# Splitting the last feed-forward weights on GpSimd instead of VectorE, in a four-layer conv and attention kernel

### What is the reference?

```python
x = _L0_conv_ref(x, ...)      # non-local conv block, 8 x 64 x 16 x 16
x = _L1_conv_ref(x, ...)      # binary-weight 3x3 and 1x1 convs
t = _to_tokens(x)             # 8 x 256 tokens of 64 channels
t = t + _L2_attn_ref(_ln_t(t), ...)   # 8 heads
t = t + _L2_ffn_ref(_ln_t(t), ...)    # 8 experts, top 2, gelu
t = t + _L3_attn_ref(_ln_t(t), ...)   # wavelet attention
t = t + _L3_ffn_ref(_ln_t(t), ...)    # 16 experts, top 2
x = _from_tokens(t, x)

def _L3_ffn_ref(x, gate_w, gate_b, w1, w2, w3):
    ...
    h1 = jnp.einsum('bsd,edh->bseh', x, w1)
    h2 = jnp.einsum('bsd,edh->bseh', x, w2)
    hidden = jax.nn.silu(h1) * h2
    expert_out = jnp.einsum('bseh,eho->bseo', hidden, w3)
    return jnp.einsum('bseo,bse->bso', expert_out, dispatch)
```

### What does the change do?

`split_weights` of `w3hl` moves from the VectorE program to the GpSimd program, between GpSimd's work for layer norm 1 and that for layer norm 2, behind a wait until the first gate is ready (`gates_ready`). The order inside the helper also changes: each low part now follows its own high part. Before, all high parts came first. The helper's other caller, GpSimd for `w2hl`, has one piece and keeps its order.

```diff
-        def split_weights(eng, hl, raw, experts, loaded, high, split):
-
-            eng.wait_ge(S(loaded), 16)
-            for e in experts:
-                eng.tensor_copy(hl[:, 0, e], raw[:, e]).then_inc(S(high), 1)
+        def split_weights(gp, hl, raw, experts, loaded, high, split):
+
+            gp.wait_ge(S(loaded), 16)
             for k, e in enumerate(experts):
-                eng.wait_ge(S(high), k + 1)
-                eng.tensor_tensor(hl[:, 1, e], raw[:, e], hl[:, 0, e].bitcast(F32),
-                                  ALU.subtract).then_inc(S(split), 1)
+                gp.tensor_copy(hl[:, 0, e], raw[:, e]).then_inc(S(high), 1)
+                gp.wait_ge(S(high), k + 1)
+                gp.tensor_tensor(hl[:, 1, e], raw[:, e], hl[:, 0, e].bitcast(F32),
+                                 ALU.subtract).then_inc(S(split), 1)
...
             attention_pool(gp)
             ln_pool(gp, 1)
+            gp.wait_ge(S("gates_ready"), 1)
+            split_weights(gp, w3hl, w3raw, [slice(e, e + 4) for e in range(0, EXP3, 4)], "w3_loaded", "w3_high", "w3_split")
             ln_pool(gp, 2)
...
             gate(0)
-            split_weights(dve, w3hl, w3raw, [slice(e, e + 4) for e in range(0, EXP3, 4)], "w3_loaded", "w3_high", "w3_split")
```

### What does the profiler show before the change?

The page is one execution under the profiler, slowest core; times in us unless marked ns, Lnnn a source line. Parts: engine busy times, 40 slices in busy tenths (PEclk is TensorE's granted clock), DMA queues, the critical chain, the costliest instruction groups (busy, mean ns, idle before and its releaser), DMA issues.

```text
span 407.0 us, 6942 instructions
## 1 busy us (share of the span) xinstructions
PE 346.5 (85%) x2177; PEld 244.5 (60%) x2179; DVE 283.3 (70%) x679; ACT 214.6 (53%) x527; POOL 174.7 (43%) x178
## 2 busy tenths in 40 slices
PE   5666368999999999999879799857267999999996
PEld 2552256788788878887567344444065766666662
DVE  2867787788877888787579696687796544555541
ACT  0534357777677767778546544360334534444441
POOL 4020125545455554545410000140110599999984
PEclk9967579999999999999988899988568899999999
DMA  6916000000000000000000794000000866666521
GB/s 184 235 30 209 0 0 2 1 2 3 0 0 0 0 0 0 0 0 2 0 2 3 270 404 159 0 0 2 0 1 13 299 219 208 209 210 217 195 101 52
DMA packets 17002, 32.87 MB, mean 81 GB/s; under 512 B 6032, under 2 KB 9808, under 8 KB 16976
## 3 DMA queue, kind: packets, MB, share of 16 engines
q1 hardware_dynamic: 16976, 32.55, 24.2%
HBM read 31.83 MB, written 0.72 MB: 80 GB/s over the span
## 4 chain that ended last, share of the span: by engine, by line
PE 66%; DVE 18%; ACT 7%; issue 4%; DMA 2%; POOL 0%; SPq 0%; DVEq 0%; ACTq 0%; POOLq 0%
PE ps L1019 15%; PE ps L1027 7%; PE ps L853 7%; PE ps L880 7%; PE ps L864 6%; PE ps L975 4%; ACT va_vb L615 2%; PE ps L967 2%; DVE ln L1501 2%; PE ps L829 2%; DVE negmax L1581 2%; DVE XS L379 2%; PE ps L830 2%; PE ps L906 1%; PE ps L1110 1%
## 5 line engine op out<-in xcount | busy, mean ns | idle before, releaser
L502 POOL TENSOR_TENSOR va_vb<-va_vb,rowinv 128x512 f32<-128x512 f32 x64 | 67.1, 1049 | 72.4 <-DVE rowinv L1588 72.4
L615 ACT ACTIVATE va_vb<-ps,negmax 128x256 f32<-128x256 f32 x128 | 59.4, 471 | 11.9 <-DVE negmax L1581 11.7
L1019 PE MATMUL ps<-XS,w3hl 128*128 128x512 f32 x256 | 64.7, 412 | 0.7 <-ACT gT L586 0.7
L730 ACT ACTIVATE wy<-ps 128x512 f32<-128x512 f32 x64 | 38.2, 598 | 47.3 <-PE ps L1019 47.3
L1019 PEld LDWEIGHTS ps<-XS,w3hl 128*128 128x128 f32 x256 | 49.6, 196 | 17.5 <-issue 4.9
L1581 DVE TENSOR_REDUCE negmax<-ps 128x2 f32<-128x512 f32 x64 | 44.0, 687 | 6.4 <-PE ps L853 4.7
L853 PE MATMUL ps<-keys_gates,xcur 128*128 128x256 f32 x256 | 46.5, 303 | 2.2 <-DVE keys_gates L1573 1.4
L864 PE MATMUL ps<-consts,va_vb 128*128 128x128 f32 x256 | 39.4, 277 | 5.1 <-POOL va_vb L502 3.1
L460 POOL TENSOR_TENSOR xn<-T,lnc 128x512 f32<-128x512 f32 x4 | 4.2, 1041 | 92.0 <-DVE lnc L1509 92.0
L853 PEld LDWEIGHTS ps<-keys_gates,xcur 128*128 128x128 f32 x256 | 34.3, 189 | 14.3 <-issue 11.3
L864 PEld LDWEIGHTS ps<-consts,va_vb 128*128 128x128 f32 x256 | 29.7, 147 | 10.5 <-POOL va_vb L502 4.2
(11 more groups left out here) (321 smaller groups left out, 706.4 us busy)
## 6 DMA issues: line engine op xcount, KB each, us to landing
pT<-gates_row SPq DMA_DIRECT2D x18, 512.0 KB, 4.7
vproj<-gates_row SPq DMA_DIRECT2D x16, 512.0 KB, 5.4
gate_row_keys<-gates_row SPq DMA_DIRECT2D x14, 512.0 KB, 5.2
early<-in_f_in SPq DMA_DIRECT2D x1, 2048.0 KB, 9.1
consts<-in_consts SPq DMA_DIRECT2D x1, 816.0 KB, 5.1
x<-in_x SPq DMA_DIRECT2D x1, 512.0 KB, 3.5
w2raw<-in_f_in SPq DMA_DIRECT2D x1, 512.0 KB, 3.6
out<-in_f_out SPq DMA_DIRECT2D x1, 512.0 KB
```

Source lines behind the costliest of these rows:

```text
L502: gp.tensor_tensor(prob[:, n % 4], prob[:, n % 4], rowinv[:, n % 4, :].unsqueeze(2).broadcast_to([P, U, N]), ALU.mult).then_inc(S("p_scale ...
L615: ins = act.activation(prob[:, n % 4, u, :], ps[:, 1 + n % 2, u * N:(u + 1) * N], ACT.Exp, bias=negmax[:, n % 4, u:u + 1], accum_out=rowsu ...
L730: act.activation(act_out[:, kk % 2, :], ps[:, 2 * (kk % 3), :], ACT.Silu).then_inc(S("f3_act"), 1)
L1019: mm = pe.matmul(ps[:, 2 * (kk % 3) + w, :], w3hl[:, s, e, w * HID:(w + 1) * HID], XS[:, c * CHUNK:(c + 1) * CHUNK], start=(s == 0), stop= ...
```

### How long did it take before?

| | before |
|---|---|
| median of 3 runs | 409.46 us |
| profiled execution, its own time | 408.8 us |
| its span | 407.0 us |
| TensorE busy | 346.5 us (85%) |
| VectorE busy | 283.3 us (70%) |
| ScalarE busy | 214.6 us (53%) |
| GpSimd busy | 174.7 us (43%) |
| chain that ended last, by engine | PE 66%, DVE 18%, ACT 7%, issue 4%, DMA 2% |

### What did the forecast say?

The prediction took the gate row's load, not VectorE, to bound the stage. Removing 7.0 us of split counted 0 on the path and the overlap 0 to 0.7 us, giving 409.6 us, range 408.3 to 411.2.

### Did it help?

New time over old: 1.0093, so slower.

The changed kernel takes 412.62 us, the median of 8 runs (411.78 to 414.43), against 409.63 us for the kernel before, measured 8 times beside it (408.7 to 410.96). The ratio is 1.0093, with a 95% interval of 1.0072 to 1.0114: slower by about 0.9%, or 3 us. The profiled execution of the changed kernel has a span of 411.2 us.

A forecast was written before the change was run, and what follows sets the result against it.

The forecast's parts named there:

- VectorE's split was off the path: Before the first gate multiply: removing 7.0 us from VectorE gains 0, since it then idles 3.55 us for the gate row.
- Cost and slack on GpSimd: Moved split on GpSimd: four pieces cost 13.6 us, ending near 232.5; next work at 260.86, some 28 us of slack.
- The price of the overlap: Gate multiplies from 229.4 to about 232.5 us: some five of 0.69 us stretch by 22%, adding 0 to 0.7 us.
- the 22%: Assumed stretch of VectorE's multiplies, from GpSimd's 128 x 512 multiply: 1.27 us beside busy VectorE against 1.04 for others.
- The way to slower: Under the overlap: VectorE's multiplies take twice as long, GpSimd's split stretches too; about 3 us added, 412.5 us.

### Why was the prediction wrong?

The main cause of the outcome: GpSimd's last piece of the split, a rounding and a subtraction that read SBUF, was still running when the gate row landed, and it held VectorE's first two gate multiplies. They took 1.22 and 2.83 us instead of about 0.69 each, on the path that sets the end. With that one piece put behind the multiplies the kernel took 410.37 us against 410.56 for the kernel before (ratio 0.9991, interval 0.997 to 1.0011). With the change as made it took 412.62 against 409.63.

- **VectorE's split was off the path: right.** The prediction put the gain of removing it at 0, since VectorE idled for 3.55 us behind it until the gate row landed. After the change VectorE idles for 10.76 us and ends at the same load. The 7.0 us became waiting.
- **Cost and slack on GpSimd: right.** Forecast were 13.6 us, done near 232.5 us. It took 14.1 us (219.71 to 233.82). GpSimd's next work and the last layer's first use of the weights were far off, as said, and nothing waited for the split's results.
- **The price of the overlap: this step failed.** The prediction saw that both engines would work in SBUF from about 229.4 to 232.5 us, and that TensorE does wait for the multiplies there. It priced this as a slowdown in proportion, five multiplies of 0.69 us longer by 22%, or 0 to 0.7 us (the product is 0.76). The two do not share, they exclude each other instruction by instruction. What the runs showed is two multiplies held for 2.67 us together, and a loss of 3 us. With the whole split started when the first multiply was done, multiplies took up to 2.84 us, one between every two GpSimd instructions, and the kernel took 417.6 us, 1.6% over the kernel before. With the last piece replaced by memsets, which write zeros to the same places but read nothing, the multiplies stayed at 1.29 us a pair and the kernel at 410.84 us (ratio 1.0006).
- **Where the 22% came from.** It was GpSimd's 1.27 us for a 128 x 512 multiply "where VectorE was busy beside it", against 1.04 for others. But VectorE's operations beside that one read PSUM or, in its last half microsecond, sum up one SBUF input, and none of them was held: the sum took 1.21 us there and 1.21 us again once GpSimd was done. Beside the split it was the same for PSUM: with the split started before the gate, VectorE's four operations on PSUM kept their 2.48 us, while four multiplies with both inputs in SBUF went from 1.43 to 7.00 us. So that row could not show what two SBUF inputs meet. That GpSimd multiply takes 1.26 or 1.27 us in all six kernels traced, with the same VectorE work beside it each time; why it is longer than 1.04 stays open.
- **The way to slower: near in kind, and its size partly luck.** The sentence on the strongest way to slower had the two engines hold each other up, for about 3 us and 412.5 us; 412.62 was measured. But it had each of some five multiplies take twice as long. In fact two were held, one by 0.53 and one by 2.14 us, and the others kept their length, so that the sums agree is partly luck. This way was given a small chance, 0.12 for any loss over 0.5%.

The sum by the traces, from the first gate multiply to the biases that TensorE adds after the fourth product: 4.71 us before (229.42 to 234.13), 7.69 us after (230.41 to 238.10), 2.98 us more. The holds are 0.53 us on the first multiply (1.22 for 0.69) and 2.14 us on the second (2.83 for 0.69), 2.67 together. The last 0.31 us are on TensorE. Its six matmul passes behind the hold took 3.67 us, against 3.36 before (230.77 to 234.13), and its granted clock was 0.50 (1.2 GHz) from 232 to 238 us after it had waited from 228.4 to 231.7 and again for 0.79 us before 234.4, where before it was back at full clock (2.4 GHz) by 234. On this path the gate row's 4.10 us for 3.85 add about 0.26 us and make up the 3.25 us by which the stage from the write of the gates to the first statistics of layer norm 2 grew (39.19 to 42.44). That part is no consequence of the hold: the two edits without a loss show 4.15 us (last piece behind the multiplies) and 4.39 us (memsets). Nor need it cost time: with 4.15 us the stage took 39.24 us, as long as before.

The profile before held a row that shows such a hold. In its layer norm 1 a VectorE operation on 16 elements per partition takes 1.04 us right beside a GpSimd instruction, where a like one just ahead of it takes 0.18. VectorE's timeline of the kernel before:

```profile
208.64 0.18 DVE L1509 TENSOR_SCALAR lnc<-lnc 128x16 f32<-128x16 f32 x1
...
208.93 1.04 DVE L1511 TENSOR_SCALAR lnc<-lnc 128x16 f32<-128x16 f32 x1
```

GpSimd's of the same stretch:

```profile
208.89 1.04 POOL L460 TENSOR_TENSOR xn<-T,lnc 128x512 f32<-128x512 f32 x1 [7.65 <-DVE lnc L1509]
```

GpSimd's starts 0.04 us earlier, and the small operation ends as it ends (209.97 and 209.93). It is so in all four layer norms of that kernel. A length that fits the neighbour engine's instruction and not the operation's size is the sign of a hold. This operation, a tensor_scalar, has only one SBUF input. So two SBUF inputs are not the only thing that meets a hold, although a reciprocal and the maxima with one input were not held. No run here varied the kind of one-input operation, so where that line runs is not shown.

The Trainium skill's page "SBUF — State Buffer", section "Who interferes with whom", states the rule: a VectorE instruction with two SBUF inputs contends with a GpSimd instruction that reads SBUF, and not with one that only writes it. The traces agree on both halves (2.83 us beside the subtraction, 0.69 beside the memset). In its section "SBUF: two separate sides" that page of the Trainium skill calls this an exclusive lock for the whole instruction and not a split of bandwidth, where whoever starts first has it; the first multiply that ended 0.55 us behind the rounding agrees.

### What carries over to other kernels?

Before work moves to GpSimd, look not only at whether GpSimd has the slack and who waits for the result, but at which VectorE instructions will run beside it. Each one with two inputs in SBUF, beside a GpSimd instruction that reads SBUF, can wait for the rest of that instruction, and so can a tensor_scalar with one (1.04 us here for 0.18). Price it as whole instructions (here up to 2.1 us each), not as a percentage, and put the moved work where VectorE idles or reads PSUM: here the same piece cost about 3 us at 230 us and nothing at 254 us.

### What did the runs show of the hardware?

- VectorE's two-input multiplies and GpSimd's reading instructions alternate one at a time when both engines have several to do: with the whole split beside them, eight GpSimd instructions held eight multiplies. These took 1.34 to 1.52 us beside a rounding and 2.83 or 2.84 us beside a subtraction, for 0.69 us alone. The roundings took 1.43 to 1.50 us (1.04 alone) and the subtractions 2.67 or 2.68 us (2.35 to 2.40 alone).
- The wait is inside the held instruction's busy time in the trace. It shows as length, not as idle time with a releaser, so the list of waits does not name GpSimd: in the changed kernel TensorE's wait is put down to the VectorE multiply.
- Small operations are held too. A tensor_scalar on 16 elements per partition, with one SBUF input, lost 0.86 us (1.04 for 0.18), and a 128 x 128 subtraction 0.98 us (1.27 for 0.29).
- A delay of 11.5 us on VectorE in this stage (the whole split beside the multiplies) cost the kernel only 6.7 us by the ratio, and the stage 8.1 us in the trace. The 2.7 us of the change as made were not taken back.
